# Linear attention on TensorE: one scores stage a tile on four 32-row groups in four PSUM banks, with the projection ahead of the products of the heads

**Profile.** One profiled execution on the slowest core, in us unless ns is written; L12 is line 12 of the kernel. 1 busy time (PEld: TensorE's weight loads), 2 busy tenths in 40 slices (PEclk: granted clock), 3 DMA queues, 4 the chain that ended last, 5 costly groups with the idle time before them and its releaser, 6 DMA issues. The chain is left out here.

```text
span 3250.1 us, 62344 instructions
## 1 busy us (share of the span) xinstructions
PE 3083.9 (95%) x24516; PEld 2045.6 (63%) x24516; DVE 2466.7 (76%) x4826; ACT 2066.0 (64%) x3764; POOL 554.3 (17%) x612
## 2 busy tenths in 40 slices
PE   7999979997999988997999999999999999997998
PEld 6899967776889978994434333334433333343998
DVE  7433557865533379993998999999999999983887
ACT  5544534434744545652387888887788888876665
POOL 3322234543422143220000000000000000001222
PEclk9999989988999999998699999999999999998999
DMA  4211120001211020003301303030303030000000
GB/s 133 77 46 35 54 63 2 1 2 37 85 58 46 27 59 1 1 1 92 40 15 36 46 2 41 2 41 2 41 2 41 2 41 3 2 2 1 14 14 27
DMA packets 60961, 100.43 MB, mean 31 GB/s; under 512 B 7632, under 2 KB 44160, under 8 KB 57984
## 3 DMA queue, kind: packets, MB, share of 16 engines
q1 hardware_dynamic: 54144, 78.62, 11.1%
q0 software_dynamic: 6528, 17.83, 1.7%
HBM read 65.36 MB, written 30.93 MB: 30 GB/s over the span
## 5 line engine op out<-in xcount | busy, mean ns | idle before, releaser
L2261 DVE TENSOR_REDUCE smxp<-psum 128x1 f32<-128x512 f32 x2048 | 1258.5, 681 | 43.8 <-PE psum L2112 42.5
L2221 ACT ACTIVATE spr<-psum 128x512 f32<-128x512 f32 x2048 | 1114.6, 596 | 270.9 <-PE psum L2136 224.0
L2112 PE MATMUL psum<-sks,sqs 48*128 48x512 f32 x2048 | 785.9, 465 | 12.8 <-DMA sqs<-q_parts 12.1
L2136 PE MATMUL psum<-sqs,sks 50*128 50x512 f32 x2048 | 755.5, 454 | 0.0
L2153 PE MATMUL psum<-spr,sv 128*32 128x256 f32 x8192 | 658.6, 393 | 10.7 <-ACT sot L2228 8.7
L2112 PEld LDWEIGHTS psum<-sks,sqs 48*128 48x128 f32 x2048 | 323.3, 190 | 435.5 <-issue 386.0
L2153 PEld LDWEIGHTS psum<-spr,sv 128*32 128x32 f32 x8192 | 162.9, 108 | 381.0 <-ACT spr L2221 292.3
L2136 PEld LDWEIGHTS psum<-sqs,sks 50*128 50x128 f32 x2048 | 303.0, 186 | 16.0 <-issue 9.3
L1838 POOL MEMSET fhqb<- 128x64 f32 x3 | 0.3, 152 | 1502.7 <-POOLq L2025 1502.7
L526 PE MATMUL psum<-w_a,hsa_hi 128*128 128x256 f32 (+1 forms) x1088 | 197.6, 280 | 1.2 <-DVE hsa_lo L776 1.2
L526 PE MATMUL psum<-w_b,hsb_hi 128*128 128x256 f32 (+1 forms) x1088 | 197.1, 279 | 1.1 <-DVE hsb_lo L776 1.1
(11 more groups left out here) (413 smaller groups left out, 6018.7 us busy)
## 6 DMA issues: line engine op xcount, KB each, us to landing
sks<-q_parts SPq DMA_DIRECT2D x42, 256.0 KB, 9.3
sqs<-q_parts SPq DMA_DIRECT2D x42, 256.0 KB, 19.9
q_parts<-spart SPq DMA_DIRECT2D x16, 512.0 KB, 3.0
f_routed_a<-yoa SPq DMA_DIRECT2D x9, 512.0 KB, 2.9
f_routed_b<-yob SPq DMA_DIRECT2D x9, 512.0 KB, 2.9
x<-in_L_attn_x_dram SPq DMA_DIRECT2D x8, 512.0 KB, 6.7
yoa<-in_L_ffn_w_dram SPq DMA_DIRECT2D x16, 256.0 KB, 2.8
xga<-f_sorted_a SPq DMA_DIRECT2D x8, 512.0 KB, 3.8
```

What stands on the lines that cost most here:

```text
L2112: e.matmul(bank(what), QS[n % 2][rows, pr, q0:q0 + P], KS[n % 2][rows, pr, jc * GW:(jc + 1) * GW], start=True, stop=True, tile_position=(H ...
L2136: e.matmul(out, KS[n % 2][rows, pr, jt * P:(jt + 1) * P], QS[n % 2][rows, pr, ic * GW:(ic + 1) * GW], start=True, stop=True, tile_position ...
L2221: e.activation(PR[j % 2][:, HEAD[i], :], src, ACT.Exp, scale=float(DH) ** -0.5).then_inc(*done.up)
L2261: e.tensor_reduce(out[:, r // (2 * GT * IC), r // (2 * IC) % GT, r // 2 % IC, r % 2:r % 2 + 1], bank(what), AX.X, ALU.max).then_inc(*pm_fr ...
```

**Starting point.**

- median of 3 runs: 3252.14 us (3241.11 to 3254.14)
- profiled execution, its own time: 3252.12 us
- span of the profiled execution: 3250.1 us
- PE busy: 3083.9 us (95%)
- DVE busy: 2466.7 us (76%)
- ACT busy: 2066.0 us (64%)
- POOL busy: 554.3 us (17%)
- scores of `attn0` (L1252), first and last start: 463.8 and 774.1 us

**Computes.**

```python
x = x + 0.5 * L0_ffn(layernorm(x))
x = x + L0_attn(layernorm(x))          # the layer that is changed
x = x + 0.5 * L0_ffn(layernorm(x))
x = x + 0.5 * L1_ffn(layernorm(x))
x = x + L1_attn(layernorm(x))
x = x + 0.5 * L1_ffn(layernorm(x))

def L0_attn(x):
    q, k, v = ((x @ W.T).reshape(B, L, 16, 16) for W in (Wq, Wk, Wv))
    q, k = elu(q) + 1.0, elu(k) + 1.0
    kv_cumsum = cumsum(einsum('blhd,blhe->blhde', k, v), axis=1)
    k_cumsum = cumsum(k, axis=1)
    out = einsum('blhd,blhde->blhe', q, kv_cumsum)
    denom = clip(einsum('blhd,blhd->blh', q, k_cumsum), 1e-06, None)
    return (out / denom[..., None]).reshape(B, L, 256) @ Wo.T
```

**Change tried.** The scores of a tile become one stage at the end of the step: eight matmuls on four 32-row groups, into four banks. The two more banks are `po` (the bank of the products of the heads) and `pqk` (the bank of the projection of q and k), so the scores now wait until both were read, and the next user of each waits for the mask or copy of its scores. The projection moves ahead of the products of the heads, and these wait for VectorE's masks before their first matmul. VectorE's order in a step is new: the output is added to x first, minimum and maximum of the projection come early, the quantising of weights comes after them, and both masks come last. ScalarE does the exponential and the copy of v earlier and both copies of scores last. The operations and their sizes are the same.

```diff
+                quads = (pat[0], pat[1], po, pqk)
...
                         def heads_product(t):
                             qt, st, at, v = QT[t % 3], ST[t % 2], AT[t % 2], V[t % 4]
                             e.wait_ge(*st_ok(t + 1))
-                            if t:
-                                e.wait_ge(*os_ok(t))
+                            e.wait_ge(*at_vec(2 * t + 2))
...
-                            e.wait_ge(*at_vec(2 * t + 2))
                             e.wait_ge(*at_pool(2 * t + 2))
...
                         def qk_turn(t):
                             e.wait_ge(*qk_ok(t + 1))
+                            if t:
+                                e.wait_ge(*qt_ok(t))
...
-                        def scores(t, half):
-
-                            j = 2 * t + half
+                        def scores(t):
+
                             e.wait_ge(*qe_ok(t + 1))
-                            if j:
-                                e.wait_ge(*at_vec(j))
-                                e.wait_ge(*at_act(j))
+                            e.wait_ge(*qk_ok(min(t + 3, T)))
+                            if t:
+                                e.wait_ge(*at_vec(2 * t))
+                                e.wait_ge(*at_act(2 * t))
+                                e.wait_ge(*os_ok(t))
                             else:
                                 e.wait_ge(*w_lo(4))
                             for k in range(KD):
-                                for i in range(2):
-                                    rows = slice(32 * (2 * half + i), 32 * (2 * half + i + 1))
-                                    m = e.matmul(pat[i][:, 2 * k * P:2 * (k + 1) * P], QT[t % 3][rows, KD + k, :],
+                                for q in range(4):
+                                    rows = slice(32 * q, 32 * (q + 1))
+                                    m = e.matmul(quads[q][:, 2 * k * P:2 * (k + 1) * P], QT[t % 3][rows, KD + k, :],
                                                  QE[t % 2][rows, k, :, :].rearrange("p i n -> p (i n)"),
                                                  start=(k == 0), stop=(k == KD - 1), skip_group_check=True,
-                                                 tile_position=(32 * (2 * half + i), 0))
-                                    if k == KD - 1:
-                                        m.then_inc(*sc_ok.up)
+                                                 tile_position=(32 * q, 0))
+                            m.then_inc(*sc_ok.up)
...
                             if t:
                                 e.wait_ge(*qk_ok(t))
+                            if t >= 3:
+                                e.wait_ge(*at_act(2 * (t - 3) + 1))
                             split_product(pqk, xt, [w[:, :, 0:2 * D] for w in wqkv0T]).then_inc(*proj.up)
...
                             if stage(n, 8):
                                 output(n - 8)
+                            if stage(n, 2):
+                                project(n - 2)
                             if stage(n, 5):
                                 heads_product(n - 5)
...
                             if stage(n, 4):
-                                scores(n - 4, 0)
-                            if stage(n, 2):
-                                project(n - 2)
+                                scores(n - 4)
                             weights(n, True)
-                            if stage(n, 4):
-                                scores(n - 4, 1)
...
                     @block.scalar
+                            if stage(n, 2):
+                                t = n - 2
+                                e.wait_ge(*min_ok(t + 1))
+                                e.activation(MN[:, 1, :], MN[:, 0, :], ACT.Exp).then_inc(*exp_ok.up)
...
                             if stage(n, 4):
-                                copy_scores(n - 4, 0)
...
+                                copy_scores(n - 4, 3)
+                                copy_scores(n - 4, 1)
                             weights(n, True)
-                            if stage(n, 4):
-                                copy_scores(n - 4, 1)
...
                     @block.vector
                         for n in range(T + 8):
+                            if stage(n, 8):
+                                t = n - 8
+                                e.wait_ge(*out_ok(t + 1))
+                                e.tensor_tensor(x[:, t, :], pv[:, 0:D], x[:, t, :], ALU.add).then_inc(*u_ok.up)
                             if stage(n, 1):
...
                             if stage(n, 6):
                                 divide(n - 6)
+                            if stage(n, 2):
...
+                                e.tensor_scalar(MN[:, 0, :], pqk, 0.0, None, ALU.min).then_inc(*min_ok.up)
+                            if stage(n, 8):
+                                e.wait_ge(*u_ok(n - 7))
+                                tile_stats(e, n - 8)
+                            if stage(n, 2):
...
+                                e.scalar_tensor_tensor(out=QK[t % 4][:], in0=pqk, scalar=0.0, in1=MN[:, 1, :],
+                                                       op0=ALU.max, op1=ALU.add).then_inc(*qk_ok.up)
                             if stage(n, 0):
...
                             weights(n, False)
...
+                            weights(n, True)
+                            if stage(n, 4) and n > 4:
+                                before(n - 4)
                             if stage(n, 7):
...
                             if stage(n, 4):
                                 mask_scores(n - 4, 0)
...
+                                mask_scores(n - 4, 2)
...
                     @block.gpsimd
                             if stage(n, 4):
-                                mask_odd(n - 4, 0)
+                                mask_odd(n - 4, 0, 3)
+                                mask_odd(n - 4, 1, 1)
                             weights(n, True)
-                            if stage(n, 4):
-                                mask_odd(n - 4, 1)
```

More of the change, by code:

```diff
@@ L1331, in weights, with copy_scores @@
                                              ACT.Copy).then_inc(*misc_free.up)
-                        def copy_scores(t, half):
-                            j = 2 * t + half
-                            e.wait_ge(*sc_ok(2 * j + 2))
+                        def copy_scores(t, q):
+                            e.wait_ge(*sc_ok(t + 1))
                             if t >= 2:
                                 e.wait_ge(*po_ok(t - 1))
-                            e.activation(four(AT[t % 2], 2 * half + 1),
-                                         pat[1].rearrange("p (k i n) -> p k i n", k=KD, i=2),
+                            e.activation(four(AT[t % 2], q),
+                                         quads[q].rearrange("p (k i n) -> p k i n", k=KD, i=2),
                                          ACT.Copy).then_inc(*at_act.up)
@@ L1356, in _ @@
                                 e.activation(XT[t % 2][0][:], misc[:, 0:D], ACT.Copy).then_inc(*xhi.up)
+                            if stage(n, 2):
+                                t = n - 2
+                                e.wait_ge(*min_ok(t + 1))
+                                e.activation(MN[:, 1, :], MN[:, 0, :], ACT.Exp).then_inc(*exp_ok.up)
+                                e.wait_ge(*proj(2 * t + 2))
+                                if t >= 4:
+                                    e.wait_ge(*kv_ok(t - 3))
+                                e.activation(V[t % 4][:, 0:NH * V1].rearrange("p (h e) -> p h e", e=V1)[:, :, 0:DH],
+                                             pv[:, 0:D].rearrange("p (h e) -> p h e", h=NH),
+                                             ACT.Copy).then_inc(*v_ok.up)
                             if stage(n, 5):
@@ L1438, in before, with mask_scores @@
                                             ALU.mult).then_inc(*st_ok.up)
-                        def mask_scores(t, half):
-                            j = 2 * t + half
-                            e.wait_ge(*sc_ok(2 * j + 1))
+                        def mask_scores(t, q):
+                            e.wait_ge(*sc_ok(t + 1))
                             if t >= 2:
                                 e.wait_ge(*po_ok(t - 1))
-                            e.tensor_tensor(four(AT[t % 2], 2 * half), pat[0].rearrange("p (k i n) -> p k i n", k=KD, i=2),
+                            e.tensor_tensor(four(AT[t % 2], q), quads[q].rearrange("p (k i n) -> p k i n", k=KD, i=2),
                                             causal[:].unsqueeze(1).unsqueeze(1).to_broadcast([P, KD, 2, P]),
@@ L1475, in _ @@
                                 divide(n - 6)
+                            if stage(n, 2):
+                                t = n - 2
+                                e.wait_ge(*proj(2 * t + 1))
+                                if t:
+                                    e.wait_ge(*qk_ok(t))
```

(16 more changed lines are left out.)

**Effect.** Change in run time: -1.1%.

The changed kernel takes 3211.56 us (median of 4 runs, 3210.73 to 3219.84) against 3253.14 us before. The ratio is 0.989 with an interval of 0.9871 to 0.9908, so it is faster by 1.1%, 41.6 us. The prediction said 3234 us and 3221 to 3251 us: the direction was right and the gain more than twice as large.

What follows compares the result with a forecast made beforehand. The prediction took TensorE to bound steps without quantising and VectorE those with it. Gains of 17 us and 4 us, less about 3 us for unseen waits, made some 18 us: 3234 us, range 3221 to 3251 us.

Steps and rivals of the forecast that it cites:

- TensorE bounds the plain steps, and the scores get 0.75 to 1.0 us shorter: In 19 linear attention steps without quantising, TensorE has no gaps and saves 0.75 to 1.0 us each; 17 us in sum.
- VectorE bounds the quantising steps, 0.3 us gained each: In some 13 linear attention steps with quantising, VectorE is nearly full and sets the length; 0.2 to 0.4 us gained each.
- Less 3 us for waits that can't be seen: In the linear attention, about 3 us taken off the summed gain for waits the prediction could not see.
- The way to slower, masks that come last behind the quantising: Quantising steps: TensorE idles for VectorE's last masks, 13 steps 2 us longer, lower clock, 3270 us; over 0.5% slower: chance 0.11.

**Why the prediction was too small.**

**What the change gained, in one place.** The median fell from 3253.1 to 3211.6 us. Measured again beside the kernel before, the two were 3214.2 and 3246.3 us, 32.1 us apart. Of the first difference some 5.7 us are chance, in a stretch of a later layer; the steps of the changed layer gave 36.2 us. The main cause is that the eight matmuls of the scores now stand together: the stage holds TensorE for 1.08 us a step in place of two times 1.07. With the halves put apart again, and nothing else changed, the kernel took 3240.2 us, 28.6 us more, and the layer 23.6 us more. The second cause is that VectorE's quantising no longer runs into a GpSimd mask in the steps that quantise. With the halves apart but the new order kept, such a step takes 9.3 us, and in the kernel before 10.1.

**"TensorE bounds the plain steps, and the scores get 0.75 to 1.0 us shorter": right, and slightly small.** The stage was estimated at 1.1 to 1.4 us and measured 1.08, so TensorE gained 1.06 us. The estimate leaned on the products of the heads, 32 records in 1.08 us; those run on four groups of 32 columns of the array and not on row groups, and the measured stage shows that it holds for row groups too. The 19 steps other than the 12 of ordinary quantising gave 16.5 us together, against 17 predicted as 19 times 0.9. That they match is luck, two errors that cancel: nine of the eleven plain steps gained 1.2 to 2.2 us each, and the eight around the long quantising of the down projection gained only 3.3 us in sum. In two of these, of 16.0 and 14.9 us, TensorE still waits for VectorE. Five of the other six, which turn two pieces of weights, gained only 0.3 us each, since TensorE waits there up to 0.5 us for ScalarE's copy of a turned piece. The step of 9.35 us from which the prediction started is of this kind.

**"VectorE bounds the quantising steps, 0.3 us gained each": this is the step that failed.** It was the term of 4 us in the sum, 13 steps times 0.3; 12 such steps gained 19.6 us, 1.6 each. VectorE was busy 70.0 of 80 us, and the prediction took that for work that no order could shorten, so that TensorE's shorter scores would mostly become idle time. But it had noted itself that a quantising operation takes 1.39 us while GpSimd masks, and drew nothing from it: that operation starts 0.19 us after a GpSimd mask of 1.29 us and ends 0.29 us after it. Busy time held a wait of some 0.96 us in each step. When GpSimd's second mask was cut to one column in the kernel before, with all of VectorE's work kept, that operation took 0.43 us, the step fell from 10.09 to 9.34 us, and the kernel took 3230.5 us, 21 us less than before. Leaving five of seven quantising operations out gave the same 9.34 us: at that length TensorE bounds the step. The changed kernel ends the quantising before the GpSimd masks begin, so the two no longer meet in these steps, TensorE bounds ten of the twelve, and the shorter scores count in full: 0.75 + 1.06 = 1.8 us. The other two take 9.5 us. In them another operation of GpSimd, the one that makes the tile `aqe` for the scores, starts 0.05 and 0.09 us ahead of the same quantising operation, which then takes 1.50 and 1.46 us, and TensorE waits 1.2 us; in the ten others VectorE is ahead by 0.1 to 0.3 us. So in most of these steps the gain rests on a lead of some 0.1 us.

**"Less 3 us for waits that can't be seen": hardly needed.** The new waits are covered in the steps without long quantising, as was estimated. What covers them is the place of the projection. With it moved back right before the scores, together with ScalarE's part of it but with VectorE's order kept, plain steps took 10.2 to 10.5 us in place of 7.2 to 7.9, and the kernel 3324.6 us, 75 us slower than the one before. VectorE's addition of the output at the start of the step is needed as well: behind the minimum it made TensorE wait 26.8 us in 24 steps, and the kernel took 3236.5 us.

**The way to slower, masks that come last behind the quantising, did not happen.** TensorE needs the masks only behind the output product and the projection, some 3.5 us after the scores, and in the whole layer it waited 0.4 us for VectorE's masks and 1.3 us for GpSimd's. The order in itself is delicate, though: in the kernel before, taking the mask ahead of the quantising, which seems to serve TensorE, made it 19 us slower, since VectorE then stood idle for the second half of the scores.

**What stays open.** The times differ from the sum of the layer's steps by up to 10 us in either direction, in part because a stretch at the start of the last attention took from 131 to 146 us in profiled executions whose code there is the same. The version with the scores' matmuls in another order, whose layer took the same 270 us as the changed kernel's, had a median of 3222.1 us; in its profiled execution, 3225.7 us, that stretch took 145.7 us and not 130.7. What decides that stretch was not looked into. Nor was it tried how much of the quantising steps' gain an order could give that keeps the scores in two halves and the projection in its old place.

**What to carry to other kernels.**

Put matmuls that use separate row groups next to one another, with all their waits ahead of the first: here a second pair of groups then cost nothing (1.08 us for four groups, 1.07 for two), and half a stage cost as much as a whole one. Before calling an engine full, compare one operation's time with the same operation's time elsewhere; if VectorE's SBUF operation is three times as long as it should be and ends just behind a GpSimd operation, the busy share may hold a wait. Shorten or leave out one of the two to see what the step would take without it, and when you move one, look at what it meets next: with the mask taken ahead of the quantising the same GpSimd mask held up another operation. Then look for the longest single step that is left: cutting two long VectorE sequences in halves and spreading the turns gave another 22 us here.

**What the runs showed of the hardware that had not been expected.**

- The order of matmuls on different row groups inside one uninterrupted stage made no difference: groups 0 to 3 in turn, or 0 and 1 twice and then 2 and 3 twice, gave 1.08 and 1.09 us for sixteen records, and the same number of them ran in each 0.3 us. The turn of the divided output between the halves, two matmuls on the full array, brought back 1.07 us for each half. The Trainium skill's page "TensorE: Matmul & The Clock Gate", section "Part 3: Packing small matmuls — row/col tiling", gives a factor of 3.07 for four row groups at 512 columns; here four groups did with 256 columns twice the work of two in the same time, and one group alone was not measured.
- An operation of 16 elements a partition, which takes 0.17 us, took 0.98 us beside a GpSimd mask: it began at 602.93, 0.33 us into the mask, and ended at 603.91, the mask at 603.88. This collision cost the rest of the other engine's operation, not a share of its own.
- A collision does not always fall on VectorE: where VectorE's operation had begun 0.09 us earlier, it took its normal 0.43 us, and GpSimd's took 1.47 us in place of 1.28. Where GpSimd's had begun 0.05 us earlier, VectorE's took 1.50 us and GpSimd's 1.27.
